# Resetting the semaphores between stages on five engines in place of one

### Which function is being tuned?

```python
# layer 0, for each of the D = 2 blocks
x = x + _conv(x, pos_w[i], pos_b[i], 1, groups=x.shape[1])
y = x.transpose(0, 2, 3, 1)
y = y + _attn(_ln(y, ln1_g[i], ln1_b[i]), qkv_w[i], ...)   # 64 windows, top 4 chosen by routing, plus a 5x5 depthwise convolution
y = y + _glu(_ln(y, ln2_g[i], ln2_b[i]), fc1_w[i], ...)    # 1x1 and 3x3 depthwise convolution, GELU, gate
x = y.transpose(0, 3, 1, 2)
# layer 1
for _ in range(INNER_STEPS - 1):
    grads = jax.grad(loss_fn)(params)
    moms = tree_map(lambda m, g: INNER_MOM * m + g, moms, grads)
    params = tree_map(lambda p, m: p - INNER_LR * m, params, moms)
modification = _modifier(params_f, x)
return x + residual_scale * gate * modification
```

### What does the change do?

The loop over the semaphores in `clear` is dealt out to five engines: engine k takes every fifth semaphore beginning with the k-th, clears it and, where it has a starting count, adds that right away. Before, GpSimd cleared all of them and then added all starting counts. A call with one semaphore gives it to GpSimd, and one with two gives the second to VectorE.

```diff
@@ -124,14 +124,32 @@
+        def renew(eng, mine):
+            for s in mine:
+                eng.sem_clear(s)
+                if s in start:
+                    eng.sem_inc(s, start[s])
+
         with nc.Block() as reset:
             @reset.gpsimd
             def _(pool):
-                for s in sems:
-                    pool.sem_clear(s)
-                for s, v in start.items():
-                    pool.sem_inc(s, v)
-
+                renew(pool, sems[0::5])
+
+            @reset.vector
+            def _(dve):
+                renew(dve, sems[1::5])
+
+            @reset.scalar
+            def _(act):
+                renew(act, sems[2::5])
+
+            @reset.sync
+            def _(sp):
+                renew(sp, sems[3::5])
+
+            @reset.tensor
+            def _(pe):
+                renew(pe, sems[4::5])
     IMG = [I["x"]] + [dram(f"IMG{i + 1}", [N, P, RP + 2, W]) for i in range(D)]
     X1 = dram("X1", [N, P, RP, W])
```

### Where does the old version spend its time?

One profiled execution on the slowest core, in us unless ns is written; L12 is line 12 of the kernel. 1 busy time (PEld: TensorE's weight loads), 2 busy tenths in 40 slices (PEclk: granted clock), 3 DMA queues, 4 the chain that ended last, 5 costly groups with the idle time before them and its releaser, 6 DMA issues. The chain is left out here.

```text
span 13236.9 us, 172983 instructions
## 1 busy us (share of the span) xinstructions
PE 11684.4 (88%) x61006; PEld 5768.3 (44%) x61006; DVE 7745.5 (59%) x8677; ACT 6213.2 (47%) x8062; POOL 3398.7 (26%) x2078
## 2 busy tenths in 40 slices
PE   7989999899899799899998998998878887788878
PEld 4544444345433255444443363336245553255542
DVE  3445555324555444455552265552589996699992
ACT  2435555204422144355550062222578885688875
POOL 2320000000123233100000002220067773277760
PEclk9999999999999899999999999999989998999999
DMA  4543232697633255423228894333200001200006
GB/s 123 170 150 80 77 86 72 154 226 265 227 106 110 80 159 167 123 76 87 75 72 206 199 328 147 113 106 136 103 27 25 22 25 52 72 22 25 22 16 203
DMA packets 999941, 1499.88 MB, mean 113 GB/s; under 512 B 93424, under 2 KB 887088, under 8 KB 897200
## 3 DMA queue, kind: packets, MB, share of 16 engines
q1 hardware_dynamic: 931504, 1428.12, 36.1%
q10 hardware_dynamic: 68096, 67.12, 1.6%
HBM read 839.98 MB, written 655.10 MB: 113 GB/s over the span
## 5 line engine op out<-in xcount | busy, mean ns | idle before, releaser
L1210 DVE TENSOR_REDUCE a_mx<-ps_p 128x16 f32<-128x1024 f32 x1024 | 1255.3, 1226 | 1240.8 <-PE ps_p L1091 1240.5
L1173 ACT ACTIVATE a_pr<-ps_k 128x1024 f32<-128x1024 f32 x1024 | 992.3, 1021 | 827.7 <-PE ps_k L1111 793.4
L1091 PE MATMUL ps_p<-a_kb,a_q 64*128 64x256 f32 x8192 | 1168.0, 403 | 210.4 <-DVE a_mx L1210 208.2
L1091 PEld LDWEIGHTS ps_p<-a_kb,a_q 64*128 64x128 f32 x8192 | 727.4, 187 | 1088.5 <-DVE a_mx L1210 714.8
L1368 PE MATMUL ps_l<-l_v,l_band 128*128 128x512 f32 x2560 | 1109.7, 595 | 99.1 <-DMA l_v<-V 96.5
L532 POOL TENSOR_TENSOR g_xd<-g_xs 128x1280 f32<-128x1280 f32 x64 | 149.5, 2336 | 3441.7 <-DMA g_x<-X 3441.7
L1683 ACT ACTIVATE g_ge<-g_xc,dwb 128x1024 f32<-128x1024 f32 x256 | 280.0, 1140 | 1548.3 <-DVE g_xc L1702 1548.3
L2581 DVE RECIPROCAL den<-den 128x512 f32<-128x512 f32 x256 | 855.1, 3340 | 2.2 <-ACT den L2508 2.2
L2588 DVE RECIPROCAL den<-den 128x512 f32<-128x512 f32 x256 | 853.9, 3336 | 0.0
L1521 ACT ACTIVATE x_sq<-ps_c 128x512 f32<-128x512 f32 x256 | 152.9, 597 | 1465.2 <-PE ps_c L1486 1465.2
L1368 PEld LDWEIGHTS ps_l<-l_v,l_band 128*128 128x128 f32 x2560 | 485.1, 190 | 723.9 <-issue 704.5
(11 more groups left out here) (364 smaller groups left out, 24162.7 us busy)
## 6 DMA issues: line engine op xcount, KB each, us to landing
xs<-IMG SPq DMA_DIRECT2D x192, 1024.0 KB, 4.7
AO<-a_ao SPq DMA_DIRECT2D x128, 1024.0 KB, 7.5
g_xs<-XH SPq DMA_DIRECT2D x64, 1280.0 KB, 6.0
X<-p_x SPq DMA_DIRECT2D x64, 1024.0 KB
XH<-p_xh SPq DMA_DIRECT2D x64, 1024.0 KB, 3.9
V<-p_v SPq DMA_DIRECT2D x64, 1024.0 KB, 3.9
a_xs<-XH SPq DMA_DIRECT2D x64, 1024.0 KB, 9.9
l_v<-V SPq DMA_DIRECT2D x256, 256.0 KB, 11.3
```

What stands on the lines that cost most here:

```text
L1091: mm = nc.tensor.matmul(pp[:, k, t, :], q[rows_of, i % 4, px], kb[rows_of, i % 4, :, :].rearrange("p h k -> p (h k)"), start=True, stop=True)
L1173: nc.scalar.activation(pr[:, h, pair, :, :], pk[:, pair, :, :], ACT.Exp).then_inc(S["probs_ready"], 1)
L1210: nc.vector.reduce_max(mx[:, i % 2, 2 * g:2 * g + 2, :, 8].rearrange("p t (k h) -> p k t h", k=2), pp[:, :, :, :].rearrange("p k t (h c) - ...
```

### What were the times without the change?

| | us |
|---|---|
| time, median of 3 runs | 13243.92 (13230.94 to 13251.06) |
| the profiled execution: its own time | 13238.77 |
| the profiled execution: span of the profile | 13236.9 |
| TensorE matmul busy | 11684.4 (88%) |
| VectorE busy | 7745.5 (59%) |
| ScalarE busy | 6213.2 (47%) |
| GpSimd busy | 3398.7 (26%) |
| mean granted TensorE clock, as a share of full speed | 0.955 |

### What did the forecast say?

The prediction put the gain at stage borders, where no arithmetic engine works: cutting 1844 serial reset operations to a longest share of 387 takes off 1457 times 67 ns, 98 us, giving 13146 us, range 13118 to 13180.

### Did it help?

The edit saved 0.68% of the run time.

| | before | after |
|---|---|---|
| time, median | 13246.52 us of 4 runs (13230.94 to 13251.06) | 13159.95 us of 4 runs (13152.93 to 13166.22) |
| the profiled execution: span | 13236.9 us | 13164.3 us |
| the 21 large resets, added up | 131.9 us | 48.4 us |
| the rest of the profiled span | 13105.0 us | 13116.0 us |
| mean granted TensorE clock | 0.955 | 0.959 |

The ratio is 0.9932, with a 95% interval of 0.9920 to 0.9944: 86.6 us less by the medians, 74 to 106 us by the interval.

A forecast was written before the change was run, and what follows sets the result against it.

The forecast's parts named there:

- Nothing overlaps the reset, its whole length lies on the path: Borders between stages: a reset is its own block, entered after all engines leave; VectorE idles 8.81 us at the first positional.
- A clear on GpSimd costs 66 to 69 ns: Pauses less a 0.65 us hand-over: 69 ns per operation in the positional reset, 66 before layer 1's Gram pass.
- The longest share is 387 operations, at 67 ns each: Whole-stage resets: of 1844 operations the longest engine share is 387; 1457 times 67 ns takes off 98 us.
- The doubt: What a clear costs on the other four engines: at twice GpSimd's price the gain would still be 72 us.
- An increment costs as much as a clear: Large resets: clears and increments counted together at one price, the positional reset's 95 and 24 at 69 ns each.
- The resets may be served one after another: Rival: shared hardware serializes five engines' writes, and entering some sixty resets costs 0.3 us each: 13262 us; within 0.2%, chance 0.03.
- TensorE coming back sooner to full speed: Shorter pauses between stages may let TensorE regain its clock sooner; nothing was counted for it.

### Why was the prediction right, and where its sum was off?

**The main cause.** The kernel is 86.6 us faster because the resets between its stages are shorter: the 21 large ones, during which no engine works, went from 131.9 us to 48.4 us in the traces, 83.5 us less. Resets were also made longer and shorter by other means, and the kernel followed each time. With all clears on TensorE alone they took 231.4 us and the median rose from 13251.6 to 13348.9 us; with one clear over the whole range they took 33.9 us and it fell to 13137.8 us. Over six kernels that differ only in how they reset, with resets from 34 to 231 us, the rest of the profiled span stays between 13101.8 and 13116.0 us.

**"Nothing overlaps the reset, its whole length lies on the path": right.** The pause of VectorE at the first positional border was 8.81 us and is 3.16 us, with the reset's block still the releaser. What the resets gave up, the kernel gained, within the spread of single executions. Nothing that had been hidden below a reset appeared when those without starting counts were taken down to 0.85 us.

**"A clear on GpSimd costs 66 to 69 ns": right.** The prediction worked it out from the pauses alone. In the trace the 95 clears ahead of routing run from 940.3 to 946.6 us, 67 ns apart on average.

**"The longest share is 387 operations, at 67 ns each": the term that was mis-sized.** The prediction gave the engine that ends last 387 of the 1844 clears and increments, at GpSimd's price: 26 us beside the hand-overs, and so a gain of 98 us. The 21 resets gave back 83.5, which is 14 us less, and the time came out 14 us above the 13146 forecast. Engines do not clear at one price. In the changed kernel's reset ahead of routing the clears stand 58 ns apart on SyncE, 66 on ScalarE, 71 on GpSimd, 84 on VectorE and 130 on TensorE, which was given as many as the others and ends each of the 21 resets last. With TensorE doing all of them alone they stood 120 ns apart, and the usual step was 117 ns in both kernels, so this is its own price and not a queue of five writers. On TensorE the 21 chains of the changed kernel begin 2.6 us after GpSimd's first clears and last 39.5 us, and 6.3 us of hand-overs follow: the 48.4 us measured. TensorE reaches the hand-over 9.8 us, added up, after the last of the other four; that is most of the 14 us, and VectorE's price above 67 ns is in the remainder. The doubt was named ahead, with 72 us as the gain at twice GpSimd's price on all four other engines; it held nearly for TensorE alone. Dealing to four engines without TensorE brings the resets to 44.7 us.

**"An increment costs as much as a clear": wrong, on both sides of the change.** With an instruction of its own an increment took 78 ns on GpSimd. Right behind a clear it has none and rides on the clear, for about 35 ns (99 ns from such a clear to the next, against 64). The new order, each increment right behind its clear, was also part of the change, and the prediction read it as neutral. With it alone on GpSimd the resets went from 131.9 to 122.1 us, so about 10 of the 83.5 us come from the order and the other 74 from the dealing out; dealing out in the old order was not run. The two misses worked against each other: in the changed kernel 48 increments ride on TensorE's clears for some 38 ns each (155 ns to the next clear against 117), where one with an instruction of its own costs 151, so TensorE's chains would have been some 5 us longer in the old order.

**"The resets may be served one after another": did not happen.** In the changed kernel the five chains of clears start within 0.13 us and run beside each other; VectorE's spacing is 84 ns with four writers and with five. Nor did the four more engines that enter each small reset cost the 0.3 us that this rival gave them: a reset of one semaphore usually takes 0.36 us before and after.

**The rest of the span.** The profiled span fell by 72.6 us, less than the 83.5 of the resets, since the rest of it was 10.9 us longer. That lies in single passes: the second depthwise convolution 4.9 us longer and the first 3.0 us shorter, the two forward passes in the loop 3.0 and 4.3 us longer and the last one 3.3 us shorter, the second backward pass 2.4 us longer, while attention kept its length (1479.70 and 1479.53 us). The profile after is of the slowest of the four executions (13166.22 us, 6 above their median) and the one before is of an execution of 13238.77 us, 8 below the median there, which is the 14 us between 72.6 and 86.6. Three of the four further kernels have a shorter rest than the kernel before. Nothing ties the difference to the change.

**The clock.** The prediction counted nothing for TensorE coming back sooner to full speed, and that was right. The mean granted clock rose from 0.955 to 0.959 and was 0.951 with TensorE clearing alone. Before, the lower level (0.5 of full speed, 1.2 GHz) was granted for 1194 us, of which TensorE spent 620 in matmuls; after, for 1093 us, of which 623; with TensorE clearing alone, for 1298 us, again 623. So the mean moved because there was less idle time at the lower level, and the changed kernel's matmuls gained nothing. In the two kernels with the shortest resets of all (33.9 and 44.7 us) those matmuls spent 605 and 615 us there; the rest of their spans is only 3 and 2 us shorter than before, so no run here shows a gain clear of the spread.

### What carries over to other kernels?

Price each engine before dealing work out in equal shares: for a chain of semaphore clears the equal fifth that TensorE got was the longest, and four engines without it finished sooner. Before spreading a serial chain over engines, look for an instruction that does it whole: one clear of a range of 95 took 0.55 us on one engine, where 95 took 6.4, and the kernel gained at least as much as with all five engines. Take a price from many steps or from the usual one: one or two gaps of 0.2 to 0.4 us among some 20 steps made a mean of 130 ns out of a usual 117 here, and one of 95 out of 78. Bookkeeping that counts as nobody's busy time is found as the idle time that all engines share at a border, and its instructions can be read under the line that issues them.

### What did the runs show of the hardware that was not expected?

- A semaphore clear usually takes 117 ns on TensorE's queue, with nothing else running or among five writers (means 120 and 130), and 64 ns on GpSimd's (mean 67); among five writers it took 58 ns on SyncE's. An increment with an instruction of its own takes 151 ns on TensorE's and 78 on GpSimd's, and one right behind a clear on GpSimd's adds about 35 ns to that clear.
- The Trainium skill, "Advanced Engine Details and Errata", section "Clock Domains", gives the sequencers of SyncE, ScalarE, GpSimd and TensorE one clock of 1.2 GHz and VectorE's 0.96 GHz. VectorE's 84 ns beside ScalarE's 66 are near that ratio of 1.25. But SyncE's 58, GpSimd's 71 and TensorE's 117 ns do not follow from one clock, so the agreement may be chance, and no run here shows what the differences come from.
- One clear of 95 semaphores takes 547 ns, 5.8 ns for each, so it is not free, but a twelfth of 95 single ones. One of 42 takes 264 ns.
- GpSimd's clears last 38 ns in the kernel before and 44 ns in the changed one, and usually stand 64 and 71 ns apart. The longer duration is not the other engines' doing: a lone clear of the changed kernel, when no other engine clears, takes 44 ns as well, and so does a lone clear in the kernel with one range. The cause stays open.
